# The shift row of the second layer norm: summed over k on GpSimd, then one ones-product

### Which function is being tuned?

```python
mod = (silu(c) @ wmod).reshape(1, 6, 1, 512)
sa, ca, ga, sb, cb, gb = (mod[:, i] for i in range(6))
ga = (2 * (ga >= 0) - 1) * maximum(abs(ga), 0.25)        # gb alike
h = layernorm(x) * (1 + ca) + sa
x = x + ga * attention(h)      # 4-bit weights with scales, rope, causal, 32 heads on 8 key heads
h = layernorm(x) * (1 + cb) + sb                         # sb is the row that the change touches
x = x + gb * ((silu(h @ Wg.T) * (h @ Wu.T)) @ Wd.T)
```

### Which lines change?

Sb's four tiles are multiplied by silu(c), one scalar per partition, on GpSimd in period 6 (four `tensor_scalar`, in place), and added into the first tile at the start of the last stage (three `tensor_tensor`). TensorE then makes one product with a column of ones in place of four with silu(c). `MOD1` moves on TensorE from the end of period 6 into the last stage, behind `O1`. The other three rows stay. All orders are rewritten, those of the start too; the diff shows those of the periods and the last stage for TensorE, GpSimd and the DMA queue and of the last stage for ScalarE, and leaves out the others.

```diff
@@ orders @@
-TENSOR_PERIOD = ("Q0 S0 K0 S1 Q1 K1 K2 Q2 K3 PV S2 K4 O0 K5 K6 K7 T0 O1 S3 Q3 T1 O2 KS0 V0 O3 T2 V1 T3 MOD0 QT V2 KS1 "
-                 "T4 T5 MOD1 R V3")
-POOL_PERIOD = ("wv_scale q_add1 wv_low k_sine0 k_rotate0 o_add0 q_add2 o_add1 k_sine1 q_add3 spread k_rotate1 k_low0 "
-               "o_add2 o_add3 k_low1")
-SYNC_PERIOD = "mod0 int0 wk int6 int3 sq3 mod1 int2 int1 so0 int7 int4 wv int5"
-TENSOR_LAST = ("S0 S1 PV T0 S2 O0 O1 T1 S3 T2 T3 O2 T4 T5 O3 last_PV last_O0 last_O1 R last_O2 last_O3 MOD2 MOD3 HT "
-               "GU0 GU1 GU2 MT0 GU3 MT1 GU4 DN0 DN1 MT2 MT3 GU5 DN2 MT4 GU6 MT5 DN3 DN4 MT6 DN5 DN6")
-SCALAR_LAST = ("cast_o0 cast_o1 exp0 exp1 cast_o2 cast_o3 ctx_high turn_high0 last_cast_o0 exp2 turn_high1 turn_high2 "
-               "exp3 last_cast_o1 turn_high3 turn_high4 turn_high5 last_ctx_high last_cast_o2 last_cast_o3 cast_gu0 "
-               "cast_gu1 n2_root cast_gu2 h2_high silu0 cast_gu3 cast_gu4 silu1 silu2 mid_high0 mid_high1 silu3 "
-               "cast_gu5 cast_gu6 mid_high2 silu4 mid_high3 silu5 mid_high4 silu6 mid_high5 mid_high6")
-POOL_LAST = "o_add0 o_add1 spread o_add2 so_gate0 o_add3 so_gate1 base so_gate2 so_gate3 last_o_add"
-SYNC_LAST = "last_so int1 raw0 x_own int2 mod2 raw1 mod3 raw2 raw3 raw4 int3 raw5 raw6 int0"
...
+TENSOR_PERIOD = ("Q0 S0 K0 Q1 S1 K1 K2 K3 Q2 PV S2 K4 O0 K5 T0 K6 O1 K7 Q3 S3 O2 T1 KS0 V0 O3 T2 V1 MOD0 V2 V3 T3 R QT "
+                 "KS1 T4 T5")
+POOL_PERIOD = ("wv_scale q_add1 wv_low k_sine0 k_rotate0 q_add2 o_add0 o_add1 k_sine1 q_add3 spread k_low0 k_rotate1 "
+               "o_add2 weigh_rows1 o_add3 k_low1")
+SYNC_PERIOD = "int2 int0 mod0 wk mod1 int1 int3 wv int6 sq3 so0 int7 int5 int4"
+TENSOR_LAST = ("S0 PV S1 T0 S2 O0 O1 MOD1 S3 T1 T2 T3 T4 O2 T5 O3 last_PV last_O0 last_O1 R last_O2 last_O3 MOD2 MOD3 "
+               "HT GU0 GU1 GU2 MT0 GU3 MT1 GU4 DN0 MT2 MT3 DN1 GU5 DN2 MT4 GU6 MT5 DN3 DN4 MT6 DN5 DN6")
+SCALAR_LAST = ("cast_o0 exp0 cast_o1 ctx_high turn_high0 cast_o2 exp1 cast_o3 last_cast_o0 exp2 turn_high1 exp3 "
+               "turn_high2 turn_high3 turn_high4 last_cast_o1 turn_high5 last_cast_o2 last_cast_o3 last_ctx_high "
+               "n2_root cast_gu0 h2_high cast_gu1 cast_gu2 cast_gu3 silu0 cast_gu4 silu1 cast_gu5 silu2 mid_high0 "
+               "silu3 mid_high1 silu4 cast_gu6 mid_high2 silu5 mid_high3 mid_high4 silu6 mid_high5 mid_high6")
+POOL_LAST = "add_rows1 o_add0 o_add1 spread o_add2 so_gate0 o_add3 so_gate1 so_gate2 base so_gate3 last_o_add"
+SYNC_LAST = "int3 last_so raw0 mod2 x_own mod3 int0 raw1 int1 raw2 raw3 int2 raw4 raw5 raw6"
...
+WEIGHED = (1,)
@@ -293,7 +293,7 @@
         ctx_hi_done, ctx_lo_done, o_mult_done, o_added = (
             sem(n) for n in ("ctx_hi_done", "ctx_lo_done", "o_mult_done", "o_added"))
         wmod2_loaded = [sem(f"wmod2_loaded{v}") for v in range(4)]
-        mod2_copied, gate_steps = sem("mod2_copied"), sem("gate_steps")
+        mod2_copied, gate_steps, rows_weighed = sem("mod2_copied"), sem("gate_steps"), sem("rows_weighed")
         raw_loaded = [sem(f"raw_loaded{m}") for m in range(STEPS)]
         x_own_loaded, n2_steps, n2_centred, n2_std, h2_hi_done, h2_lo_done = (
             sem(n) for n in ("x_own_loaded", "n2_steps", "n2_centred", "n2_std", "h2_hi_done", "h2_lo_done"))
@@ -543,6 +543,21 @@
                     pool.wait_ge(o_added, n)
                 pool.tensor_tensor(acc[:, :], acc[:, :], o_scaled[:, n % 2, :], ALU.add).then_inc(o_added, 1)
 
+            def weigh_rows(v):
+
+                pool.wait_ge(wmod2_loaded[v], 16)
+                pool.wait_ge(silu_done, 1)
+                for kt in range(KT):
+                    pool.tensor_scalar(wmod2(v)[:, kt, :], wmod2(v)[:, kt, :], c_silu[:, kt:kt + 1], 1.0, ALU.mult, ALU.mult)\
+                        .then_inc(rows_weighed, 1)
+
+            def add_rows(v):
+
+                before = (2 * KT - 1) * WEIGHED.index(v)
+                for kt in range(1, KT):
+                    pool.wait_ge(rows_weighed, before + KT + kt - 1)
+                    pool.tensor_tensor(wmod2(v)[:, 0, :], wmod2(v)[:, 0, :], wmod2(v)[:, kt, :], ALU.add).then_inc(rows_weighed, 1)
+
             for step, n in steps(POOL_START):
                 if step == "ones":
                     pool.memset(ones[:, :], 1.0).then_inc(ones_ready, 1)
@@ -586,11 +601,19 @@
                     elif step == "wv_low":
                         for p in v_pair_begins(g):
                             wv_low(p)
+                    elif step == "weigh_rows" and g == NKV - 2:
+                        weigh_rows(n)
+                    elif step == "add_rows" and g == NKV - 2:
+                        add_rows(n)
             for step, n in steps(POOL_LAST):
                 if step == "spread":
                     spread(NKV - 1)
                 elif step == "o_add":
                     o_add(NKV - 2, n)
+                elif step == "weigh_rows":
+                    weigh_rows(n)
+                elif step == "add_rows":
+                    add_rows(n)
                 elif step == "so_gate":
 
                     if n == 0:
@@ -1389,6 +1412,12 @@
 
                 use = ("MOD", v, 0)
                 wait_bank(use)
+                if v in WEIGHED:
+
+                    pe.wait_ge(rows_weighed, (2 * KT - 1) * (WEIGHED.index(v) + 1))
+                    pe.matmul(bank(use), ones[:, 0:1].to_broadcast([P, P]), wmod2(v)[:, 0, :], start=True, stop=True)\
+                        .then_inc(ring_ready, 1)
+                    return
                 pe.wait_ge(wmod2_loaded[v], 16)
                 for kt in range(KT):
                     mm = pe.matmul(bank(use), c_silu[:, kt:kt + 1].to_broadcast([P, P]), wmod2(v)[:, kt, :],
```

More of the change, by code:

```diff
@@ L59, in f32 @@
     return ap.bitcast(F32)
-TENSOR_START = ("scale0 scale1 scale2 scale3 shift H0 H1 H2 H3 K0 H4 H5 K1 H6 H7 K2 K3 V0 K4 Q0 Q1 Q2 K5 Q3 K6 K7 KS0 "
+TENSOR_START = ("scale0 scale1 scale2 scale3 shift H0 H1 H2 H3 K0 H4 H5 K1 K2 H6 K3 H7 V0 Q0 K4 K5 Q1 Q2 Q3 K6 K7 KS0 "
                 "V1 V2 QT KS1 V3")
-TENSOR_PERIOD = ("Q0 S0 K0 S1 Q1 K1 K2 Q2 K3 PV S2 K4 O0 K5 K6 K7 T0 O1 S3 Q3 T1 O2 KS0 V0 O3 T2 V1 T3 MOD0 QT V2 KS1 "
-                 "T4 T5 MOD1 R V3")
-VECTOR_START = ("sums0 root0 weigh0 weigh1 tokens0 bias0 weigh2 weigh3 mod sums1 h_high0 h_low0 root1 h_high1 h_low1 "
[3 rows of a table removed]
@@ L86 @@
-SYNC_START = ("x0 ident wmod0 c wmod1 wmod2 wmod3 x1 s_k masks wk wv int5 int1 k_tables int4 sq3 int2 int0 q_tables "
-              "next_wk int7 next_wv int3 int6 next_sq3 so0")
-SYNC_PERIOD = "mod0 int0 wk int6 int3 sq3 mod1 int2 int1 so0 int7 int4 wv int5"
-TENSOR_LAST = ("S0 S1 PV T0 S2 O0 O1 T1 S3 T2 T3 O2 T4 T5 O3 last_PV last_O0 last_O1 R last_O2 last_O3 MOD2 MOD3 HT "
-               "GU0 GU1 GU2 MT0 GU3 MT1 GU4 DN0 DN1 MT2 MT3 GU5 DN2 MT4 GU6 MT5 DN3 DN4 MT6 DN5 DN6")
-VECTOR_LAST = ("gate0 min0 min1 gate1 gate2 ctx_low min2 turn_low0 gate3 o_scale0 turn_low1 min3 o_scale1 turn_low2 "
[6 rows of a table removed]
@@ L99 @@
-SCALAR_LAST = ("cast_o0 cast_o1 exp0 exp1 cast_o2 cast_o3 ctx_high turn_high0 last_cast_o0 exp2 turn_high1 turn_high2 "
[3 rows of a table removed]
-POOL_LAST = "o_add0 o_add1 spread o_add2 so_gate0 o_add3 so_gate1 base so_gate2 so_gate3 last_o_add"
-SYNC_LAST = "last_so int1 raw0 x_own int2 mod2 raw1 mod3 raw2 raw3 raw4 int3 raw5 raw6 int0"
+TENSOR_PERIOD = ("Q0 S0 K0 Q1 S1 K1 K2 K3 Q2 PV S2 K4 O0 K5 T0 K6 O1 K7 Q3 S3 O2 T1 KS0 V0 O3 T2 V1 MOD0 V2 V3 T3 R QT "
+                 "KS1 T4 T5")
+VECTOR_START = ("sums0 weigh0 weigh1 root0 bias0 tokens0 weigh2 weigh3 mod sums1 h_high0 h_high1 root1 h_low0 tokens1 "
[3 rows of a table added]
@@ new lines @@
+VECTOR_PERIOD = ("q_scale0 min0 q_scale1 k_sum1 min1 k_sum2 k_sum3 q_scale2 ctx_low min2 o_scale0 k_sum5 turn_low0 "
+                 "k_sum6 k_sum7 o_scale1 k_turn_low0 q_scale3 o_scale2 k_add0 turn_low1 min3 k_turn_low1 q_rope v_low0 "
+                 "o_scale3 turn_low2 v_low1 mod_copy0 turn_low3 q_low recip k_add1 turn_low4 v_low2 v_low3 turn_low5")
+SCALAR_START = ("silu root0 tokens0 turn_ident h_z0 h_z1 root1 h_z2 wv_cast cast_wk h_z3 tokens1 wv_high h_z4 k_start0 "
+                "cast_q0 h_z5 h_z6 h_z7 hq_high cast_q1 cast_q2 v_high0 k_start1 cast_q3 k_turn_high0 next_q0 v_high1 "
+                "next_q1 k_turn_high1 v_high2 next_q2 q_high k_high0 k_high1 next_wk next_q3 v_high3")
@@ new lines @@
+SCALAR_PERIOD = ("wv_cast k_start0 exp0 cast_o0 wv_high cast_o1 ctx_high exp1 cast_q0 k_start1 cast_o2 turn_high0 exp2 "
+                 "cast_q1 k_turn_high0 turn_high1 cast_o3 k_turn_high1 k_high0 v_high0 turn_high2 exp3 v_high1 v_high2 "
+                 "turn_high3 q_high cast_wk v_high3 cast_q2 turn_high4 turn_high5 k_high1 cast_q3")
+POOL_START = "ones zero_acc k_sine0 k_rotate0 zero_hi q_add1 q_add2 q_add3 k_sine1 zero_lo k_rotate1 k_low0 k_low1"
+POOL_PERIOD = ("wv_scale q_add1 wv_low k_sine0 k_rotate0 q_add2 o_add0 o_add1 k_sine1 q_add3 spread k_low0 k_rotate1 "
```

(7 more changed lines are left out.)

### Where does the old version spend its time?

How to read it: one execution, slowest core, us unless ns; L and a number is a source line. 1 busy time by engine, 2 the same in 40 slices (tenths; PEclk the granted TensorE clock), 3 DMA queues, 4 the chain that set the end, 5 groups by cost and what they waited for, 6 DMA issues and landing times.

```text
span 292.2 us, 4646 instructions; the slowest of 8 cores (288.0 to 292.2 us)
## 1 busy us (share of the span) xinstructions
PE 259.8 (89%) x1454; PEld 211.7 (72%) x1454; DVE 234.0 (80%) x410; ACT 169.6 (58%) x318; POOL 156.9 (54%) x129
## 2 busy tenths in 40 slices
PE   0495979889999999999999999999998987879994
PEld 0493958668788887978888797888874674625872
DVE  0669999599969987996997899699789668288675
ACT  1238664767737777773777778377464465335621
POOL 1000085794548699684959969486756605940000
PEclk9999999999999999999999999999999999999999
DMA  6999759925355734767473476257535258999000
GB/s 140 333 310 246 226 147 164 318 103 175 117 195 169 283 110 144 244 216 212 159 297 102 144 250 220 76 180 284 195 98 214 66 222 248 283 337 383 8 2 36
DMA packets 20056, 55.93 MB, mean 191 GB/s; under 512 B 2240, under 2 KB 2752, under 8 KB 17984
## 3 DMA queue, kind: packets, MB, share of 16 engines
q1 hardware_dynamic: 20032, 55.63, 59.6%
HBM read 55.36 MB, written 0.26 MB: 190 GB/s over the span
## 4 chain that ended last, share of the span: by engine, by line
PE 67%; DMA 14%; DVE 10%; ACT 3%; issue 3%; SPq 2%; DVEq 0%; ACTq 0%
DMA wmod_late<-in_wmod 6%; PE ps L1262 6%; DMA s_q<-in_sq 5%; PE ps L1356 5%; PE ps L1263 5%; PE ps L1323 4%; PE ps L1286 4%; PE ps L1321 4%; PE ps L1322 4%; PE ps L1287 4%; PE ps L1394 4%; PE ps L1377 3%; PE ps L1375 3%; PE ps L1376 3%; DMA c_col<-in_c 3%
## 5 line engine op out<-in xcount | busy, mean ns | idle before, releaser
L544 POOL TENSOR_TENSOR acc<-acc,o_scaled 128x512 f32<-128x512 f32 x28 | 38.5, 1374 | 27.5 <-DVE o_scaled L923 26.6
L524 POOL TENSOR_TENSOR k_turn<-k_raw,sinT 128x512 f32<-128x512 f32 x16 | 20.7, 1295 | 42.2 <-DVE k_raw L839 40.6
L839 DVE SCALAR_TENSOR_TENSOR k_raw<-ps,s_k,k_raw 128x512 f32<-128x512 f32 x48 | 35.8, 746 | 2.3
L1321 PE MATMUL ps<-wv_hi,hT_hi 128*128 128x256 f32 x128 | 36.8, 287 | 0.0
L1323 PE MATMUL ps<-wv_hi,hT_lo 128*128 128x256 f32 x128 | 36.2, 283 | 0.0
L1322 PE MATMUL ps<-wv_lo,hT_hi 128*128 128x256 f32 x128 | 36.1, 282 | 0.0
L686 ACT CAST pT_hi<-ps 128x512 fp32r<-128x512 f32 (+1 forms) x48 | 24.0, 517 | 15.5 <-PE ps L1356 15.0
L1286 PE MATMUL ps<-hT_hi,wk 128*128 128x512 f32 x64 | 27.6, 431 | 4.5 <-ACT wk L630 3.4
L678 ACT ACTIVATE probs<-ps,neg_max 128x256 f32<-128x256 f32 (+3 forms) x32 | 25.4, 794 | 5.6 <-DVE neg_max L898 5.4
L908 DVE TENSOR_TENSOR pT_lo<-ps,pT_hi 128x512 fp32r<-128x512 f32 (+1 forms) x48 | 28.1, 590 | 0.4 <-ACT pT_hi L686 0.3
L898 DVE TENSOR_REDUCE neg_max<-ps 128x1 f32<-128x256 f32 (+3 forms) x32 | 25.4, 816 | 0.8 <-PE ps L1347 0.7
(11 more groups left out here) (155 smaller groups left out, 745.0 us busy)
## 6 DMA issues: line engine op xcount, KB each, us to landing
w_int<-in_wq SPq DMA_DIRECT2D x32, 256.0 KB, 5.3
s_q<-in_sq SPq DMA_DIRECT2D x8, 1024.0 KB, 7.1
w_int<-in_wo SPq DMA_DIRECT2D x32, 256.0 KB, 3.5
s_o<-in_so SPq DMA_DIRECT2D x7, 1024.0 KB, 5.2
raw_in_h<-in_ffn SPq DMA_DIRECT2D x5, 768.0 KB, 17.9
x_all<-in_x SPq DMA_DIRECT2D x2, 1024.0 KB, 10.8
wmod<-in_wmod SPq DMA_DIRECT2D x4, 512.0 KB, 9.5
wk_int<-in_wk SPq DMA_DIRECT2D x8, 256.0 KB, 3.7
```

Source lines behind the costliest of these rows:

```text
L544: pool.tensor_tensor(acc[:, :], acc[:, :], o_scaled[:, n % 2, :], ALU.add).then_inc(o_added, 1)
L839: dve.scalar_tensor_tensor(out=k_raw[:, b, :], in0=bank(("K", g, n)), scalar=s_k[:, g, kt:kt + 1], in1=k_raw[:, b, :], op0=ALU.mult, op1=A ...
L1321: pe.matmul(to, hT_hi[:, kt, t], wv_hi[:, kt, :], start=(kt == 0), stop=False)
```

### What were the times without the change?

| | before |
|---|---|
| median of 3 runs (lowest to highest) | 294.12 us (293.94 to 295.6) |
| profiled execution: time, span of its slowest core | 294.01 us, 292.2 us |
| spans of the eight cores | 288.0 to 292.2 us |
| TensorE busy (matmul) | 259.8 us, 89% |
| VectorE busy | 234.0 us, 80% |
| ScalarE busy | 169.6 us, 58% |
| GpSimd busy | 156.9 us, 54% |
| DMA | 55.93 MB, mean 191 GB/s |

### What happened to the run time?

Run time went up by 1.4%.

The kernel got slower: 297.88 us median of four runs (296.93 to 299.67) against 294.49 us (293.94 to 295.6), a ratio of 1.0138 with a 95% interval of 1.0096 to 1.0179 (the two medians alone give 1.0115). The profiled execution took 298.12 us.

The account below looks back on a forecast made before the run. The prediction took TensorE as the limit in period 6, busy 24.96 of 26 us, with MOD1's products on the chain. Sum: 294.1 - 2.8 + 0.5 = 291.8 us, 8 times in 10 between 287.5 and 296.0.

Parts of the forecast that it names:

- the other orders are interleaved anew; I count them as nothing: All rewritten engine and queue orders, in periods with a full TensorE: counted as zero, with a wide range.
- the loads of MOD2 and MOD3: DMA queue: they move ahead of part of the feed-forward weights, helping only as far as the second norm is early.
- That TensorE sheds 2.8 us: Period 6, full TensorE: one MOD1 product of four stays, 0.93 of 3.70 us, so about 2.8 us go.
- A wait of the scores for the low part of the keys (S2 for kT_lo), 0.5 us: Last head: four GpSimd weighings, 5.1 us, delay kT_lo from 231.6 to near 236.7 us; 0.5 us charged for S2's wait.
- the estimate of 3.9 us: GpSimd, last stage: the sum that MOD1 waits for ends 3.9 us after kT_lo.
- The way to a slowdown that the prediction named: S2 and MOD1 wait, gates and output scales late, rewritten periods lose tenths: about 297.5 us; slower by over 1%: 0.16.

### Why was the prediction wrong?

It forecast 291.8 us, with 287.5 to 296.0 us as the range; 297.88 us lies outside, on the other side.

**The step that failed: "the other orders are interleaved anew; I count them as nothing".** The main cause of the slowdown is one of these orders, that of the DMA queue in a period. It issues the weight tile of MOD0, the row that gates the attention, behind two output weights, each held up by a cast. On the slowest core TensorE waited 2.0 us for the tile; the granted clock was 0.50 for 6.8 us from within that wait on, and MOD0's products took 6.52 us where the same products take 3.60 us on a core that did not wait. With that one load moved ahead of the two output weights, and nothing else, the ratio to the kernel before fell from 1.0138 to 1.0067 and no core waited there; with the whole period order of the queue put back it fell to 1.0046. These are some 2.1 and 2.7 us of the 6.1 us between forecast and result. From the other side: the new queue order alone in the kernel before gave 301.64 and 305.37 us, with a wait for this tile on all eight cores. The diff showed the step: `mod0` headed the queue's period and came third after it. The prediction looked at the loads of MOD2 and MOD3, which moved to a better place, and not at that of MOD0, whose lead over its use fell from 14.0 us to 6.4 us. The query scales were pushed back as well, behind the value weights, and TensorE waited up to 2.9 us for what they scale; putting the value weights later moved this wait to another load (ratio 1.008), so its share is not settled by a run.

**That TensorE sheds 2.8 us: right in size, not in worth.** MOD1's product took 0.87 us on the chain, as estimated (0.93 us). But a core without a late load or the half clock was only 0.6 us faster from the sixth head's PV (the products of probabilities with values) to the eighth and last head's (39.3 us against 39.9 us), and some 1.7 us in all, with 1.0 us from the end, where MOD2's and MOD3's loads come in time. Between these two PVs such a core's TensorE was busy for 33.5 us in place of 35.8 us, but its waits grew from 4.0 to 5.7 us: 1.2 us more ahead of the seventh head's PV and 0.6 us more behind it.

A late MOD1 has a second cost. VectorE forms the four gate steps only when MOD1's row is copied, since they use MOD1's tile as scratch, so they fall among its turns of the last head. In the kernel before, with only the sum and the late MOD1, all eight cores had the granted clock at 0.50 ahead of the last PV, and the ratio was 1.006 to 1.009. With MOD0's tile first and the gates moved behind the turns, the stretch ahead of the last PV shrank from 17.5 us or more to 16.9 us and had full clock on all cores, but the output scales and the second norm then came late, TensorE waited 4.0 us for the norm in place of 1.1 us, and the ratio was 1.0148. So the gates are squeezed from both ends once MOD1 stands in the last stage.

**That the arithmetic might be what costs: no.** With MOD1 made by four products again, no sum on GpSimd, and all orders kept, the ratio was 1.0131, no better than the change.

**A wait of the scores for the low part of the keys (S2 for kT_lo), 0.5 us: it did not come.** The four weighings ahead of it on GpSimd took 2.69 us, not 5.1 us, and were over before its input was there. The three additions took 4.03 us, near the estimate of 3.9 us, and MOD1 waited 0.4 to 0.7 us for them on six of eight cores. The way to a slowdown that the prediction named was priced at 297.5 us, which is near the measured time by luck: the wait of S2 at its head did not come, MOD1's wait for the sum was small, and where the rewritten periods lost time, it was to late loads on some cores, not some tenths in each.

**The range** was meant to hold the rewritten orders, and ended at 296.0 us. The time is that of the slowest of eight cores: before, their spans reached from 288.0 to 292.2 us, after the change from 287.0 to 296.3 us, so the cores that waited set the time.

What stays open: the clock of 0.50 ahead of the last PV hit two cores of the changed kernel and five with MOD0's tile first, at much the same waits (2.7 to 3.7 us from the seventh head's PV to the last). It and the late query scales together are the likely rest of 0.7%, by the traces; no run took them away without a new wait. The new orders of the other engines were not run without the sum and the late MOD1, and a sum on GpSimd with MOD1 still in period 6 was not tried.

In the changed kernel the granted clock fell to 0.50 during the wait for MOD0's tile on the two cores that waited 2.0 and 1.8 us, for 6.8 and 3.4 us, and not on the four that waited 0.2 to 0.5 us. The Trainium skill's page "TensorE: Matmul & The Clock Gate", Part 1, "What's actually happening", says that the gate follows how busy TensorE has recently been. The traces agree: the clock fell at a wait, on the cores that waited.

### What carries over to other kernels?

When an order of loads is rewritten along with the work, write down for every load that moved how long its issue stands ahead of its use, before and after: 14.0 us had become 6.4 us for a 1 MB tile that took up to 8.3 us. Work taken off a full engine is worth something only if all that hangs on its result (here the gates, which wait for MOD1's copy) still finds a hole where it lands. And where the time is that of the slowest of eight cores, a wait of 2 us on some cores can cost more than 2.8 us of work shed on all: here the half clock added 2.9 us to the products behind it.

### What did the runs show of the hardware?

A `tensor_scalar` of 128x512 fp32 on GpSimd took 0.67 us (four in 2.69 us), about half of a `tensor_tensor` of the same shape (1.28 us, three additions in 4.03 us). The Trainium skill's page "GPSIMD Engine Reference", section 3.1, puts the price of `tensor_tensor` down to its two inputs, which take turns at the read port; the two times of this trace agree with that.

The half clock made eight products of 3.60 us take 6.52 us, and hit cores one by one: at MOD0 two of eight in the changed kernel, all eight with the new queue order in the kernel before.
